# Three parts of 24, 24 and 16 token tiles become 16, 28 and 20 in the expert layers of a GNN and MoE kernel

## The chip, the cores and the metric

The kernel runs on one core of one Trainium2 chip, as one launch. The metric is the device time of that launch in microseconds (us). The other seven cores are idle.

## What is computed

Eight layers change `x` (32 graphs of 256 nodes, 128 features, so 8192 tokens) one after the other, each as `x = x + layer(layernorm(x), ...)`. Four are graph layers, one is a slice attention layer, and three are mixtures of experts, which are all that the change touches:

```
# L0_ffn: 16 experts, each token goes to its 2 best
hidden = silu(x @ w1[e]) * (x @ w2[e]);  out = sum over the 2 best of weight * (hidden @ w3[e])
# L1_ffn: 8 experts, the best one only, with a capacity; nan and inf are replaced at the end
y = relu(x @ w1[e] + b1[e]) @ w2[e] + b2[e];  out = nan_to_num(y * prob * kept)
# L2_ffn: 8 experts, the 2 best, weights by a softmax over the two scores
out = sum over the 2 best of weight * (relu(x @ W1[e].T + b1[e]) @ W2[e].T + b2[e])
```

Everything is fp32.

## The kernel before

`x` stays in SBUF as 64 tiles of 128 tokens. Each layer is a stage with a barrier of all engines at both ends, and each engine runs the program that is written for it, in that order; engines meet by semaphores. `expert_block` is called three times: as `glu` (L0, names `glu_*` in the profile), as `top1` (L1) and as `top2` (L2); the profile writes `top_*` for both of the last.

An expert stage has three phases.

1. **Routing.** The 64 tiles are taken in three parts, `PARTS`. VectorE runs `moments(p)` (statistics), `normalise(p)`, `choose(p)` (which experts, from the logits), `assign(p)` (a row number for each token in a list sorted by expert, L771 for the rows; then the weights; then the table of experts of the sorted tiles, L791). Its order is moments and normalise of parts 0 and 1, choose and assign of 0, moments and normalise of 2, choose and assign of 1, then of 2. TensorE transposes y in groups of four tiles, makes the logits, and counts the chosen tokens (`count(p)`, L558 and L559) for `assign(p)`. ScalarE copies the transposed groups (`keep_y_t`), takes the square roots (`root_of`) and the exponentials (`exp_of`).
2. **The loop over sorted tiles.** GpSimd sends the tiles of a part to their rows of `sorted_in` in HBM by indirect DMAs (L511), `top` of them for each tile (`top` is 2, or 1 in `top1`), as soon as the rows of that part are known; it sends all three parts before anything else. A part has `top * tiles + E` sorted tiles (`Q[p]`), whatever the data, so the loop has `QT` = 176 iterations in `glu`, 88 in `top1`, 152 in `top2`, before and after. `load(m)` on SyncE reads two sorted tiles; the first load of a part waits until all sends of that part have landed. Each iteration transposes a tile, multiplies it up and down, and `out(n)` on VectorE (L811 or L813) writes the result; SyncE stores pairs to `sorted_out`. All engines enter the loop only after the tables of all three parts (`table_ready, 3`).
3. **Bringing the rows back.** Once all sorted tiles of a part are stored, GpSimd gathers them, tile by tile in the order of tokens (L522), `top` indirect DMAs for a tile, into a ring of `RING = 8` tiles; from the ninth tile on each gather waits until VectorE has added the tile eight before. VectorE adds: `combine(j)` (L817, L822, and statistics at L827), or in `top1` a guarded sum in four steps for four tiles (L844 to L865). The additions of parts 0 and 1 are written into the loop:

```
for p in range(len(PARTS) - 1):
    since = n - (Q0[p] + Q[p]) - 4
    if not guard and since >= 0 and since % 3 != 2 and since // 3 * 2 + since % 3 < PARTS[p]:
        combine(ended)
        ended += 1
```

So two tiles are added in three iterations (in `top1` one step in each iteration), from the fourth iteration behind the end of the part. Iteration `n` writes `out(n - 1)` first and adds then. What is left, the last part above all, is added behind the loop (in `top1` this includes what part 1 didn't reach). VectorE waits in line: an addition whose rows are not back yet holds up `hidden` and `out` behind it.

Of the kernel before, what the change touches and what calls it, by code (L numbers as in the profile page):

```python
# [348 lines left out]
                loop(dve, turn)  # L349


PARTS = (24, 24, 16)
STARTS = tuple(sum(PARTS[:p]) for p in range(len(PARTS)))
LARGEST = max(PARTS)
ROUTED = 4
GROUPS_OF = tuple(n // ROUTED for n in PARTS)
FIRST_GROUP = tuple(t // ROUTED for t in STARTS)
GROUPS_ROUTED = TILES // ROUTED
# [5 lines left out]
def expert_block(nc, core, name, w_up, w_down, gate_w, gate_b, b_up=None, b_down=None, top=2, capacity=None, guard=False, room=None, late=None):  # L364
# [3 lines left out]
    gated = b_up is None  # L368
    HC = w_down.shape[1] // P
    Q = [top * n + E for n in PARTS]  # L370
    Q0 = [sum(Q[:p]) for p in range(len(PARTS))]
    QT = sum(Q)
    BIG = 1e30
    MAGIC = float(2 ** 23)
    assert all(q % TURNS == 0 for q in Q) and QT * P <= ROWS_MAX
    with Stage(nc, name) as st:
        gw = st.sb("gate_w", [P, E])
        gb = st.sb("gate_b", [P, E])
# [17 lines left out]
        row = st.sb("row_before_tile", [1, QT])  # L396
        not_first = {n: st.sb(f"not_first{n}", [P, E, n]) for n in sorted(set(PARTS))}
        ones = st.sb("ones", [P, E])
# [59 lines left out]
        with st.block() as block:  # L458
# [67 lines left out]
            def _(pe):  # L526
# [15 lines left out]
                def route(p, count_at):  # L542
                    first = FIRST_GROUP[p]
                    if p >= 2:
                        pe.wait_ge(picked, p - 1)
                    for n in range(first, first + GROUPS_OF[p]):
                        if n - first == count_at:
                            count(p - 1)
                        y_transposed(n)
                        if n > first:  # L550
                            logit_products(p, n - 1)
                    logit_products(p, first + GROUPS_OF[p] - 1)
# [32 lines left out]
                pe.wait_ge(gate_loaded, 32)  # L585
                route(0, None)
                pe.wait_ge(upto_ready, 1)
                route(1, 3)
                route(2, 2)
                count(2)  # L590
                pe.wait_ge(weights, 16 * weight_loads)
# [17 lines left out]
            def _(act):  # L609
                def keep_y_t(n):  # L610
                    act.wait_ge(y_t_ps, n + 1)
                    if n >= 2:
                        act.wait_ge(logits_ps, n - 1)
                    nc.scalar.copy(y_t[n % 2][:], ps_t[n % 2][:]).then_inc(y_t_ready, 1)

                def exp_of(p):
                    act.wait_ge(exp_in, p + 1)
                    if top == 2:
                        nc.scalar.activation(gap[:, 0:PARTS[p]], gap[:, 0:PARTS[p]], ACT.Exp).then_inc(exp_out, 1)
                    else:  # L620
                        nc.scalar.activation(wide[0][:, 0:PARTS[p] * E], wide[0][:, 0:PARTS[p] * E], ACT.Exp).then_inc(exp_out, 1)
# [26 lines left out]
                def root_of(k, a, b):  # L648
                    act.wait_ge(variance, k + 1)
                    nc.scalar.activation(root[:, a:b], root[:, a:b], ACT.Sqrt).then_inc(rooted, 1)  # L650

                root_of(0, 0, STARTS[1])
                for n in range(4):
                    keep_y_t(n)
                root_of(1, STARTS[1], STARTS[2])
                for n in range(4, FIRST_GROUP[2]):
                    keep_y_t(n)
                exp_of(0)
                root_of(2, STARTS[2], TILES)
                for n in range(FIRST_GROUP[2], GROUPS_ROUTED):  # L660
                    keep_y_t(n)
                exp_of(1)
                exp_of(2)
                act.wait_ge(weights, 16 * weight_loads)
                act.wait_ge(table_ready, 3)
# [19 lines left out]
            def _(dve):  # L685
# [108 lines left out]
                def copy_w(n):  # L794
                    if n >= 2:
                        dve.wait_ge(up_done, n - 1)
                    v.tensor_copy(w_here[n % 2][:], wu[:, bass.ds(expert[n] * UP, UP)]).then_inc(w_ready, 1)
# [101 lines left out]
                for n in range(QT):  # L899
                    if not gated and n % TURNS == 2 and n + 2 < QT:  # L900
                        expert.update(experts_at(dve, n + 2))
                    if gated and n + 1 < QT:
                        hidden(n + 1)
                    if not act_copies and n + 2 < QT:
                        copy_w(n + 2)
                    if n >= 1:
                        out(n - 1)
                    for p in range(len(PARTS) - 1):
                        since = n - (Q0[p] + Q[p]) - 4
                        if not guard and since >= 0 and since % 3 != 2 and since // 3 * 2 + since % 3 < PARTS[p]:  # L910
                            assert ended == STARTS[p] + since // 3 * 2 + since % 3
                            combine(ended)
                            ended += 1
                        if guard and since >= 0 and since < PARTS[p]:
                            assert ended == STARTS[p] + since
                            guarded(ended // 4, ended % 4)
                            ended += 1
# [1935 lines left out]
```

## Time and profile before

| | us |
|---|---|
| time, median of 3 runs (range) | 3327.93 (3327.89 to 3328.71) |
| time of the profiled execution | 3329.38 |
| span of the profiled execution | 3327.8 |
| `glu` stage, routing to last addition | about 198 to 644 |
| `top1` stage | about 865 to 1159 |
| `top2` stage | about 1845 to 2289 |
| busy over the span: TensorE / VectorE / ScalarE / GpSimd | 2548.8 / 1968.1 / 1349.2 / 882.6 |

Busy times of engines are sums over stages that have different limits; a stage is read from its own stretch of the trace. A row of the timeline gives start, duration, engine, line, operation, `out<-in`, and in brackets the idle time of the engine before it and who ended it. An indirect DMA shows as the time GpSimd needs for it, not as that of the transfer.

### The profile page before, as it was taken

The numbers are of one execution on the slowest core, as the hardware profiler recorded it, in microseconds if no ns is written. First come the engines' busy times: TensorE is split into PE (matmuls) and PEld (weight loads), VectorE is DVE, ScalarE is ACT, GpSimd is POOL, SyncE is SP. The second block draws the span as 40 slices with busy tenths as digits, with TensorE's granted clock in tenths as the row PEclk, the third lists the DMA queues.
The fourth block names the chain that finished last, engine by engine and source line by source line (L and its number), as shares of the span: only waits on it lengthen the run. The fifth ranks groups of instructions, "written<-read, shape, count | busy, mean of one in ns | idle before, by whom it ended". The sixth has DMA issues, their size and how long they took to land. (4 is left out here: it accounts for less than half of the span.)

```text
span 3327.8 us, 59314 instructions
## 1 busy us (share of the span) xinstructions
PE 2548.8 (77%) x17102; PEld 2169.4 (65%) x17102; DVE 1968.1 (59%) x7147; ACT 1349.2 (41%) x3993; POOL 882.6 (27%) x880
## 2 busy tenths in 40 slices
PE   5864999156589489999999659993662998958877
PEld 4663988155489377777777659992551774447777
DVE  5675455343635868888888833554556992246623
ACT  3422776111169352222222136662542662224333
POOL 0117755300163400000000276455321330032100
PEclk9966999577589799999999579996765998968799
DMA  4331444200434223333331223332100221000044
GB/s 127 125 120 70 138 118 118 71 0 0 114 92 129 71 86 104 106 116 125 123 130 55 75 90 113 100 104 65 42 23 11 95 97 40 0 16 0 0 125 132
DMA packets 249451, 271.82 MB, mean 82 GB/s; under 512 B 41332, under 2 KB 202100, under 8 KB 249204
## 3 DMA queue, kind: packets, MB, share of 16 engines
q1 hardware_dynamic: 227444, 222.67, 21.3%
q0 software_dynamic: 21760, 46.18, 4.6%
q8 instruction: 116, 1.90, 0.2%
q14 instruction: 131, 1.07, 0.1%
HBM read 183.81 MB, written 81.27 MB: 80 GB/s over the span
## 5 line engine op out<-in xcount | busy, mean ns | idle before, releaser
L644 ACT ACTIVATE top_hidden<-top_ps_up,top_b_up 128x128 f32<-128x128 f32 x960 | 274.4, 369 | 101.4 <-PE top_ps_up L573 95.5
L1512 PE MATMUL _scan_ps_reset_candidate<-x,ident 128*128 128x256 f32 (+1 forms) x822 | 262.4, 404 | 1.8 <-PEq L84 1.8
L573 PE MATMUL top_ps_up<-top_rows_t,top_w_up_here 128*128 128x128 f32 x1920 | 257.2, 278 | 0.7 <-ACT top_rows_t L627 0.5
L581 PE MATMUL top_ps_out<-top_w_down,top_hidden 128*128 x1920 | 253.5, 275 | 2.5 <-ACT top_hidden L644 1.5
L522 POOL DMA_INDIRECT top_rows_back<-sorted_out,top_slot x192 | 189.5, 987 | 204.8 <-DMA sorted_out<-top_out 122.5
L500 POOL IOTA top_expert_number_int<- 128x8 int32 x2 | 0.3, 137 | 902.0 <-POOLq L84 902.0
L573 PEld LDWEIGHTS top_ps_up<-top_rows_t,top_w_up_here 128*128 128x128 f32 x1920 | 236.4, 194 | 1.8 <-ACT top_rows_t L627 1.5
L581 PEld LDWEIGHTS top_ps_out<-top_w_down,top_hidden 128*128 128x128 f32 x1920 | 233.5, 192 | 3.3 <-issue 3.3
L813 DVE TENSOR_TENSOR top_out<-top_ps_out,top_b_down 128x128 f32<-128x128 f32 x240 | 69.4, 289 | 224.2 <-PE top_ps_out L581 224.2
L573 PE MATMUL glu_ps_up<-glu_rows_t,glu_w_up_here 128*128 128x128 f32 x1408 | 190.1, 279 | 5.0 <-DVE glu_hidden L803 3.9
L573 PEld LDWEIGHTS glu_ps_up<-glu_rows_t,glu_w_up_here 128*128 128x128 f32 x1408 | 173.3, 194 | 7.0 <-ACT glu_rows_t L627 4.2
L1626 ACT ACTIVATE recur_scan_reset<-_scan_ps_reset_candidate 128x32 f32<-128x32 f32 x256 | 50.5, 197 | 265.9 <-PE _scan_ps_reset_candidate L1512 265.9
L522 POOL DMA_INDIRECT glu_rows_back<-sorted_out,glu_slot x128 | 122.4, 956 | 106.3 <-DMA sorted_out<-glu_out 68.2
L803 DVE TENSOR_TENSOR glu_hidden<-glu_silu,glu_ps_up 128x256 f32<-128x256 f32 x176 | 73.6, 418 | 127.3 <-ACT glu_silu L639 125.2
L511 POOL DMA_INDIRECT sorted_in<-glu_y,glu_slot x128 | 125.8, 983 | 83.7 <-DVE glu_slot L771 45.3
L511 POOL DMA_INDIRECT sorted_in<-top_y,top_slot x128 | 125.7, 982 | 77.3 <-issue 38.7
L1512 PEld LDWEIGHTS _scan_ps_reset_candidate<-x,ident 128*128 128x128 f32 x822 | 128.2, 195 | 8.2 <-issue 6.6
L1512 PEld LDWEIGHTS _scan_ps_reset_candidate<-recur_scan_reset_sum,recur_scan_wh 128*128 128x128 f32 x512 | 76.1, 188 | 84.5 <-DVE recur_scan_reset_sum L1658 84.5
L261 PE MATMUL power_ps_c<-power_cur,power_a_t 128*128 128x128 f32 (+1 forms) x768 | 106.3, 287 | 25.7 <-DMA power_a_t<-in_adj_t 17.3
L1630 ACT ACTIVATE recur_scan_candidate<-_scan_ps_reset_candidate 128x32 f32<-128x32 f32 x256 | 50.5, 197 | 169.0 <-PE _scan_ps_reset_candidate L1512 169.0
L261 PEld LDWEIGHTS power_ps_c<-power_cur,power_a_t 128*128 128x128 f32 x768 | 92.3, 193 | 40.3 <-DMA power_a_t<-in_adj_t 22.9
L632 ACT COPY glu_w_up_here<-glu_w_up 128x512 f32 x176 | 109.4, 622 | 10.9 <-DVEq L792 10.6
(490 smaller groups left out, 6732.4 us busy)
## 6 DMA issues: line engine op xcount, KB each, us to landing
recur_adj_adj<-adj_band_scaled SPq DMA_DIRECT2D x32, 896.0 KB, 4.5
slice_weights<-make_sw SPq DMA_DIRECT2D x32, 512.0 KB, 2.6
spread_sw<-slice_weights SPq DMA_DIRECT2D x32, 512.0 KB, 3.6
recur_scan_push_adj<-in_push_adj SPq DMA_DIRECT2D x62, 256.0 KB
top_rows<-sorted_in SPq DMA_DIRECT2D x120, 128.0 KB
sorted_out<-top_out SPq DMA_DIRECT2D x120, 128.0 KB
recur_adj_adj<-in_far_adj SPq DMA_DIRECT2D x28, 512.0 KB, 4.1
sorted_in<-zeros SPq DMA_DIRECT2D x16, 720.0 KB
```

The costliest lines, as they stand in the source:

```text
L261: last = nc.tensor.matmul(ps_c[s][h][:, 0:width], a_t[s][:, m, h * P:(h + 1) * P], cur[s][:, m, 0:width], start=m == 0, stop=m == HALVES - 1)
L511: nc.gpsimd.indirect_dma_start(core.sorted_in, bass.IndirectOffsetOnAxis(ap=slot[:, k, t:t + 1], axis=0), y(t), None).then_inc(sent[p], 16)
L522: nc.gpsimd.indirect_dma_start(back[:, t % RING, k, :], None, core.sorted_out[0:(Q0[p] + Q[p]) * P, :], bass.IndirectOffsetOnAxis(ap=slot[ ...
L573: last = nc.tensor.matmul(ps_u[n % 2][:, c * P:(c + 1) * P], w_here[n % 2][:, c * P:(c + 1) * P], g_t[n % 2][:], start=True, stop=True)
L581: last = nc.tensor.matmul(ps_o[n % 2][:, 0:D], hid[n % 3][:, c * P:(c + 1) * P], wd[:, bass.ds(expert[n] * (HC * D) + c * D, D)], start=c ...
L632: nc.scalar.copy(w_here[n % 2][:], wu[:, bass.ds(expert[n] * UP, UP)]).then_inc(w_ready, 1)
L644: last = nc.scalar.activation(hid[n % 3][:, c * P:(c + 1) * P], ps_u[n % 2][:, c * P:(c + 1) * P], ACT.Relu, bias=bu[:, bass.ds(expert[n] ...
L803: v.tensor_tensor(hid[n % 3][:], silu[n % 2][:], ps_u[n % 2][:, HC * P:2 * HC * P], ALU.mult).then_inc(hid_ready, 1)
L813: v.tensor_tensor(o[m % 2][:, n % 2, :], ps_o[n % 2][:, 0:D], bd[:, bass.ds(expert[n] * D, D)], ALU.add).then_inc(o_ready, 1)
L1512: return nc.tensor.matmul(out, lhs, rhs, start=start, stop=stop, skip_group_check=True)
L1626: a(r[:], part[:, 0, :, u, :], ACT.Sigmoid).then_inc(r_ready, 1)
L1630: a(cand[:], part[:, 1, :, u, :], ACT.Tanh).then_inc(cand_ready, 1)
```

## The change

The parts become 16, 28 and 20 tiles. The additions of part 0 begin 36 (`glu`), 26 (`top2`) or 12 (`top1`) iterations behind the end of the part, not 4; those of part 1 stay at 4. TensorE counts part 0 after one group of part 1 (three before), and ScalarE's groups, roots and exponentials are put in an order that fits.

```diff
-PARTS = (24, 24, 16)
+PARTS = (16, 28, 20)
...
+    first_adds_after = 36 if gated else 26 if top == 2 else 12
...
-                route(1, 3)
+                route(1, 1)
...
+                second, third = FIRST_GROUP[1:]
                 root_of(0, 0, STARTS[1])
-                for n in range(4):
-                    keep_y_t(n)
+                keep(0, second - 2)
                 root_of(1, STARTS[1], STARTS[2])
-                for n in range(4, FIRST_GROUP[2]):
-                    keep_y_t(n)
+                keep(second - 2, second + 1)
                 exp_of(0)
+                keep(second + 1, third - 2)
                 root_of(2, STARTS[2], TILES)
-                for n in range(FIRST_GROUP[2], GROUPS_ROUTED):
-                    keep_y_t(n)
+                keep(third - 2, third + 2)
                 exp_of(1)
+                keep(third + 2, GROUPS_ROUTED)
                 exp_of(2)
...
-                        since = n - (Q0[p] + Q[p]) - 4
+                        since = n - (Q0[p] + Q[p]) - (4 if p else first_adds_after)
```

`keep(a, b)` runs `keep_y_t` for the groups a to b-1. The sorted tiles of the parts (`Q`) go from 64, 64, 48 to 48, 72, 56 in `glu`, from 56, 56, 40 to 40, 64, 48 in `top2`, and from 32, 32, 24 to 24, 36, 28 in `top1`.

On GpSimd in `glu`, the sends of the three parts (L511 before, L512 after; the semaphore that the first of each part waits for goes by the name of an earlier owner) and the first gathers, before:

```order
30 L511 DMA sorted_in<-glu_y,glu_slot 23040x128 [waits power_rinv_ready]
31 L511 DMA sorted_in<-glu_y,glu_slot 23040x128 x47
32 L511 DMA sorted_in<-glu_y,glu_slot 23040x128 [waits power_rinv_ready]
33 L511 DMA sorted_in<-glu_y,glu_slot 23040x128 x47
34 L511 DMA sorted_in<-glu_y,glu_slot 23040x128 [waits power_rinv_ready]
35 L511 DMA sorted_in<-glu_y,glu_slot 23040x128 x31
36 L522 DMA glu_rows_back<-sorted_out,glu_slot 128x128 [waits glu_out_stored0,glu_out_stored1]
```

The same place of the changed kernel:

```order
30 L512 DMA sorted_in<-glu_y,glu_slot 23040x128 [waits power_rinv_ready]
31 L512 DMA sorted_in<-glu_y,glu_slot 23040x128 x31
32 L512 DMA sorted_in<-glu_y,glu_slot 23040x128 [waits power_rinv_ready]
33 L512 DMA sorted_in<-glu_y,glu_slot 23040x128 x55
34 L512 DMA sorted_in<-glu_y,glu_slot 23040x128 [waits power_rinv_ready]
35 L512 DMA sorted_in<-glu_y,glu_slot 23040x128 x39
36 L523 DMA glu_rows_back<-sorted_out,glu_slot 128x128 [waits glu_out_stored0,glu_out_stored1]
```

48, 48 and 32 sends have become 32, 56 and 40.

On TensorE in `glu`, from the last transposes of part 0's routing on, where `glu_ps_y_t` is a transposed group and `glu_ps_out<-glu_any_chosen` is the count of part 0, before:

```order
32 L532 MATMUL glu_ps_y_t<-ident,glu_y 128x128 x4
33 L539 MATMUL glu_ps_up<-glu_gate_w,glu_y_t 128x16 x4
34 L532 MATMUL glu_ps_y_t<-ident,glu_y 128x128 x4
35 L539 MATMUL glu_ps_up<-glu_gate_w,glu_y_t 128x16 x8
36 L532 MATMUL glu_ps_y_t<-ident,glu_y 128x128 x8
37 L539 MATMUL glu_ps_up<-glu_gate_w,glu_y_t 128x16 x4
38 L532 MATMUL glu_ps_y_t<-ident,glu_y 128x128 x4
39 L539 MATMUL glu_ps_up<-glu_gate_w,glu_y_t 128x16 x4
40 L558 MATMUL glu_ps_out<-glu_any_chosen,ones 128x384
41 L559 MATMUL glu_ps_out<-glu_any_chosen,glu_minus_behind 128x384
```

And of the changed kernel:

```order
30 L533 MATMUL glu_ps_y_t<-ident,glu_y 128x128 x4
31 L540 MATMUL glu_ps_up<-glu_gate_w,glu_y_t 128x16 x8
32 L533 MATMUL glu_ps_y_t<-ident,glu_y 128x128 x4
33 L559 MATMUL glu_ps_out<-glu_any_chosen,ones 128x256
34 L560 MATMUL glu_ps_out<-glu_any_chosen,glu_minus_behind 128x256
35 L533 MATMUL glu_ps_y_t<-ident,glu_y 128x128 x4
36 L540 MATMUL glu_ps_up<-glu_gate_w,glu_y_t 128x16 x4
37 L533 MATMUL glu_ps_y_t<-ident,glu_y 128x128 x4
```

The count of part 0 has two groups fewer ahead of it, and six groups of part 1 behind it, not three.

On VectorE in `glu`, from `out(67)` on, which is the first row of each piece, where L817 and L822 are additions, before:

```order
358 L811 TENSOR_SCALAR glu_out<-glu_ps_out 128x128
359 L817 SCALAR_TENSOR_TENSOR x<-glu_rows_back,glu_weight,x 128x128
360 L803 TENSOR_TENSOR glu_hidden<-glu_silu,glu_ps_up 128x256
361 L811 TENSOR_SCALAR glu_out<-glu_ps_out 128x128
362 L817 SCALAR_TENSOR_TENSOR x<-glu_rows_back,glu_weight,x 128x128
363 L822 SCALAR_TENSOR_TENSOR x<-glu_rows_back,glu_weight,x 128x128
```

And of the changed kernel, where the first addition now stands behind row 391, which is `out(83)`:

```order
359 L816 TENSOR_SCALAR glu_out<-glu_ps_out 128x128
360 L808 TENSOR_TENSOR glu_hidden<-glu_silu,glu_ps_up 128x256
361 L816 TENSOR_SCALAR glu_out<-glu_ps_out 128x128
362 L808 TENSOR_TENSOR glu_hidden<-glu_silu,glu_ps_up 128x256
...
391 L816 TENSOR_SCALAR glu_out<-glu_ps_out 128x128
392 L822 SCALAR_TENSOR_TENSOR x<-glu_rows_back,glu_weight,x 128x128
```

The work is the same; it stands 16 iterations later.

## Rows read from the trace of the kernel before

**Rows 1.** Busy time of glu's loop, and of top2's loop and tail
```profile
core 0: us, PE busy (x) PEld busy (x) DVE busy (x) ACT busy (x) POOL busy (x), PEclk, DMA share, GB/s
317.00:595.00 278.00, 259.85 (x2256) 254.96 (x2254) 142.19 (x490) 202.33 (x518) 162.21 (x169) 0.99 0.44 122
...
1956.00:2240.00 284.00, 283.87 (x2545) 283.68 (x2544) 131.35 (x440) 194.51 (x746) 163.66 (x169) 1.00 0.38 109
2240.00:2289.00 49.00, 0.00 (x0) 0.00 (x0) 16.15 (x60) 0.26 (x1) 30.43 (x32) 0.53 0.18 46
```

**Rows 2.** Timeline of the start of glu, all engines, in order of time
```profile
200.38 4.53 DVE L708 BATCH_NORM_STATS2 parts<-x 128x6 f32<-128x128 f32 x23
...
226.08 0.56 DVE L724 TENSOR_TENSOR glu_logits<-glu_ps_up,glu_gate_b 128x384 f32<-128x384 f32 x1
...
243.49 0.19 DVE L771 TENSOR_SCALAR glu_slot<-glu_slot_float 128x48 uint32<-128x48 f32 x1
...
278.65 0.42 DVE L724 TENSOR_TENSOR glu_logits<-glu_ps_up,glu_gate_b 128x256 f32<-128x256 f32 x1
...
291.93 0.34 DVE L771 TENSOR_SCALAR glu_slot<-glu_slot_float 128x32 uint32<-128x32 f32 x1
...
294.79 0.17 DVE L791 TENSOR_SCALAR glu_expert_of_tile<-glu_tile_expert 1x48 uint32<-1x48 f32 x1
...
305.29 0.97 POOL L511 DMA_INDIRECT sorted_in<-glu_y,glu_slot  x1 [0.30 <-issue]
...
311.04 0.69 PE L565 MATMUL glu_ps_rows<-ident,glu_rows 128*128 128x128 f32 x2 [24.25 <-DMA glu_rows<-sorted_in]
...
317.25 0.28 DVE L811 TENSOR_SCALAR glu_out<-glu_ps_out 128x128 f32<-128x128 f32 x1
```

**Rows 3.** The same of the start of top2
```profile
1883.50 0.19 DVE L771 TENSOR_SCALAR top_slot<-top_slot_float 128x48 uint32<-128x48 f32 x1
1886.93 0.18 DVE L776 TENSOR_SCALAR top_best<-top_gap 128x24 f32<-128x24 f32 x1 [3.24 <-ACT top_gap L619]
...
1924.83 0.17 DVE L791 TENSOR_SCALAR top_expert_of_tile<-top_tile_expert 1x40 uint32<-1x40 f32 x1
...
1949.21 0.69 PE L565 MATMUL top_ps_rows<-ident,top_rows 128*128 128x128 f32 x2 [29.92 <-DMA top_rows<-sorted_in]
...
1955.81 0.29 DVE L813 TENSOR_TENSOR top_out<-top_ps_out,top_b_down 128x128 f32<-128x128 f32 x1 [1.50 <-PE top_ps_out L581]
```

**Rows 4.** The same of the start of top1, VectorE alone
```profile
898.06 0.55 DVE L751 TENSOR_TENSOR_SCAN top_place<-top_not_first,top_ps_out 128x192 f32<-128x192 f32 x1 [3.96 <-PE top_ps_out L559]
...
906.11 0.35 DVE L780 TENSOR_REDUCE top_best<-top_wide 128x24 f32<-128x192 f32 x1 [2.38 <-ACT top_wide L621]
...
948.72 0.29 DVE L813 TENSOR_TENSOR top_out<-top_ps_out,top_b_down 128x128 f32<-128x128 f32 x1 [8.24 <-PE top_ps_out L581]
```

**Rows 5.** Stretches of glu's loop, L811 (out) alone, columns as above
```profile
317.20:413.90 96.70, 18.12 (x64) 1.00 0.45 136
419.00:479.70 60.70, 10.21 (x36) 1.00 0.50 129
521.90:585.20 63.30, 10.21 (x36) 0.97 0.47 125
```

**Rows 6.** What L817 waits for in glu's loop: us, times
```profile
  DMA glu_rows_back<-sorted_out,glu_slot: 28.5, 22
```

**Rows 7.** Gathers (L522) of glu's part 1; sends (L511) in top2
```profile
519.10:579.30 60.20, 45.84 (x48) 0.97 0.48 127
...
1946.00:2049.00 103.00, 78.73 (x80) 0.96 0.40 119
```

**Rows 8.** Timeline of top1's tail: first step of two groups
```profile
1134.47 0.68 DVE L844 TENSOR_TENSOR top_rows_back<-top_rows_back,top_weight 128x512 f32<-128x512 f32 x1
...
1141.61 0.68 DVE L844 TENSOR_TENSOR top_rows_back<-top_rows_back,top_weight 128x512 f32<-128x512 f32 x1
```

**Rows 9.** The group of VectorE's weight copies, over the span
```profile
L797 DVE COPY top_w_up_here<-top_w_up 128x512 f32 x152 | 65.0, 429 | 34.9 <-PE top_ps_up L573 27.7 <-issue 6.6 <-DVE top_expert_of_tile L791 0.5
```

More of the change, by code:

```diff
@@ L650, in root_of, with keep @@
                     nc.scalar.activation(root[:, a:b], root[:, a:b], ACT.Sqrt).then_inc(rooted, 1)
+                def keep(a, b):
+                    for n in range(a, b):
+                        keep_y_t(n)
+                second, third = FIRST_GROUP[1:]
                 root_of(0, 0, STARTS[1])
-                for n in range(4):
-                    keep_y_t(n)
+                keep(0, second - 2)
                 root_of(1, STARTS[1], STARTS[2])
-                for n in range(4, FIRST_GROUP[2]):
-                    keep_y_t(n)
+                keep(second - 2, second + 1)
                 exp_of(0)
+                keep(second + 1, third - 2)
                 root_of(2, STARTS[2], TILES)
-                for n in range(FIRST_GROUP[2], GROUPS_ROUTED):
-                    keep_y_t(n)
+                keep(third - 2, third + 2)
                 exp_of(1)
+                keep(third + 2, GROUPS_ROUTED)
                 exp_of(2)
```

## Prediction, made before the changed kernel was run

> **What bounds the kernel now.** I read the busy times by stretch first. The loop of `top2` is TensorE from end to end (283.87 of 284 us), that of `glu` is not quite (259.85 of 278), and behind it stands a tail of 49 us in which TensorE does nothing and GpSimd's 32 gathers are the chain [rows 1]; that of `glu` is the same from 595 to 644. So an expert stage is routing, a gap, a loop, a tail, and only the loop's TensorE work can't be moved.
>
> Then the timelines of the starts. In `glu` all three tables are ready at 294.96, but TensorE's first transpose of sorted rows is at 311.04, after 24.25 us of idleness that ended with the load of rows; that load follows the last send of part 0, which GpSimd ends at 306.26 [rows 2]. In `top2` the tables are ready at 1925.00 and TensorE waits until 1949.21 [rows 3]. So in both the 48 sends of part 0 end the gap. In `top1`, with half the sends, the first `out` comes 8.24 us behind VectorE's last routing work: routing ends it there, and VectorE had waited 3.96 us for the count and 2.38 us for an exponential [rows 4].
>
> Last the loop of `glu`. 64 iterations without additions took 96.70 us, 1.511 each. The 36 iterations with part 0's additions took 60.70, those with part 1's 63.30, where 36 x 1.511 = 54.4 would do [rows 5]. VectorE waited 28.5 us there for rows coming back [rows 6]. GpSimd needs 60.20 us for 48 gathers [rows 7], 1.254 each, 2.51 a tile, and VectorE asks for a tile every 1.5 x 1.511 = 2.27 us. It starts when the ring is nearly empty, so it falls to GpSimd's pace: lost 6.3 and 8.9 us. In `top2` an iteration takes 284/151 = 1.88 us on the mean (there are 151 steps from the first `out` to the last), a tile is asked for every 2.8 us, and TensorE never stands: nothing to gain in that loop.
>
> **The change in glu.** *Start.* Part 0 has 16 tiles. VectorE prepares 44 tiles, not 48, ahead of `choose(0)`; 48 took 25.9 us (200.2 to 226.08), so about 1.8 less after 0.4 for one more mask. From logits to rows of `sorted_in` 24 tiles took 226.08 to 243.68 = 17.6, 16 tiles 278.65 to 292.27 = 13.6 [rows 2]: 4.0 less. The rows are known at 243.7 - 1.8 - 4.0 = 237.9. The 48 sends took 62.6 us up to 306.26; 32, with 1.0 to begin and 1.28 each, end at 279.9, and their rows are loaded by 285. The tables don't come sooner by that: VectorE's work is linear in tiles and their sum is the same. It is spared about 1 us of waiting for the first exponential, which now comes early, and pays 0.4: ready at 294.4. So the gap now ends with the tables. From tables to first `out`: 0.8 for the table's registers, 1.1 for two weight copies on ScalarE, then what stood between 311.04 and 317.25 less overlap, together about 7.8 (the 8.24 of `top1` is the nearest row [rows 4]). First `out` at 302.2, where it was at 317.25: **-15.0** (bounds -13.5 to -16).
>
> *Loop.* Part 0's additions begin at `out(83)`, 302.2 + 83 x 1.511 = 427.6. GpSimd has sent all by 237.9 + 1 + 128 x 1.28 = 402.7, part 0 was stored long before, and the ring of 8 is full 20 us later. The 8 tiles of lead shrink by 0.24 us a tile over 16 tiles: VectorE never waits, so 6.3 is saved. Part 1 has 28 tiles and still begins at 4: it goes at GpSimd's pace, 8.9 becomes 8.9 + 4 x 0.24 = 9.9. The net is **-5.3** (-3 to -7).
>
> *Tail.* 40 gathers, not 32: 8 x 1.254 = **+10.0**. It is hidden by nothing, as GpSimd can't begin before the last sorted tile is stored. Together -10.3.
>
> **The change in top2.** Rows of part 0: the same 1.8, and for `choose` and `assign` half of `glu`'s 4.0, as there are 8 experts and not 16: known at 1883.69 - 1.6 - 2.0 = 1880.1. 32 sends end at 1922.0. TensorE began 1949.21 - 1945.9 = 3.3 behind the last send (1883.69 + 0.8 + 48 x 1.28 = 1945.9), so now at 1925.3. Tables: 1925.00 less the 3.24 of waiting for the exponential [rows 3], about 1921.8, and 0.8 on: 1922.6, so sends still end the gap, narrowly. **-23.9** (-22 to -25). Loop 0: GpSimd is done sending at 2044, part 0's additions begin 66 iterations behind a first `out` at 1931.9, at 2055, and part 1's end before the loop does. Tail **+10.0**. Together -13.9.
>
> Part 1's sends must be covered by the loop of part 0, which is now 40 iterations, not 56: 56 sends from 1922.0 end at 1994, and their first load is wanted about 34 iterations behind 1931.9, at 1996, and would not hold TensorE until about 1999. Margin 5 us. In `glu` they end at 352 and are wanted at 367.
>
> **The change in top1.** The count of part 0 has two groups fewer ahead of it, so 2.9 of the 3.96 go, and the 2.38, less 0.3 for the mask and 0.8 for logits of 28 tiles that come late behind six groups: **-4.2** at the first `out`. In the loop part 0 no longer waits for its rows: -0.8. Of part 1, 24 of 28 tiles fit, so 4 + 20 are left for the tail, not 4 + 16: one group of four more at 1141.61 - 1134.47 = 7.14 us [rows 8], **+7.1**. Together +2.1.
>
> **Sum.** -10.3 - 13.9 + 2.1 = -22.1 us. The profiled execution took 3329.38 (span 3327.8); the median of the runs is 1.45 lower. So the profile of the changed kernel should show a span near 3305.7, and the median is 3327.9 - 22.1 = 3305.8, said as 3306.
>
> **A rule against it.** While VectorE copied weights, 80 sends of `top2` took 103 us, 1.288 each [rows 7], against 1.28 ahead of the loop: the copies cost them nothing to speak of. The Trainium skill, "SBUF — State Buffer", section "SBUF: two separate sides", says that a VectorE copy of fp32 from SBUF to SBUF locks GpSimd out of the port by which it writes descriptors. By the rule each send would wait out such copies, and the row would show it; it does not, so the rule sets no term, and stands as the first rival.
>
> **Rivals.**
> 1. *Part 1's sends come late in top2.* A weight copy stands in every iteration of 1.88 us. If each of the 38 copies beside those 56 sends held GpSimd for its own 0.43 us [rows 9], they would end 16 us later, 11 beyond the margin, and TensorE would stand for 11: 3317. Against it: the pace of [rows 7]. 7 in 100.
> 2. *The moved additions still wait in glu,* because GpSimd starts late or the ring's handshake costs more. Then 6.3 is not saved: 3312. Against it: at 427.6 the ring has been full for 5 us. 10 in 100.
> 3. *The other side: the start isn't ended by the sends.* If something else ends it (tables, logits of 28 tiles behind the count, table loads of ScalarE), only the tails and the small gains remain: +27.1 in tails, -0.6 and -3 of earlier tables, -4.2, -6.1 in loops, so +13: 3341. The three starts bring 43 us in my sum; the kernel gets slower when they bring less than 21. Against it: the gaps of 24.25 and 29.92 us on TensorE ended with the rows' load, with the tables long ready. 4 in 100 for all stages, and 4 for one alone; in `top2` that gives back 20 us: 3326.
> 4. *More is gained:* part 1 in `glu` loses less than 9.9, or tails overlap more. 3298. 5 in 100.
>
> **How the numbers follow.** My forecast has 70 in 100, with its own range of 3301 to 3311: bounds of 1.5 on either side for `glu`'s start, 2 for its loop, 1.5 for `top2`, 2 for `top1`. Rivals 2 and 4 lie at its edges; with them and the near half of rival 1 the range is 3298 to 3316. A measurement of this kernel can tell about 0.2%, 6.7 us, from no change. Slower by more: rival 3 in all stages, 0.04. Same: rival 3 in one, 0.04. Faster: the rest, 0.92.
>
> **What would show it.** In `glu`, rows of part 0 known at 238, tables at 294, TensorE's wait of 24.25 down to about 8 and ended by the table; first `out` at 302; no waiting of additions between 427 and 463, and at GpSimd's pace after that. In `top2`, first `out` at 1932 less what was gained before, iterations of about 1.89 all through, no stop at the fortieth. Tails of 59 us with 40 gathers each; in `top1` one group more. It is wrong if the gap in front of a loop stays, if TensorE stops at a part's first row, or if a tail grows by more than its gathers.

## The result, and the profile after

The changed kernel takes 3307.85 us (median of 3 runs, 3307.23 to 3307.9) where the kernel before took 3327.93: a ratio of 0.9932, 95% interval 0.9918 to 0.9946. Its profiled execution has a span of 3305.6 us, 22.2 less than before; 22.1 was said. In a later round of runs, where the kernel before took 3333.21, it gave 0.993 (0.9916 to 0.9943).

The three expert stages, each measured from its first statistics to the last reciprocal of its tail (start: up to the first `out`, which in `top1` and `top2` includes an address step 0.1 us ahead of the row shown; loop: from there to the end of the last `out`; tail: the rest):

| us | start | loop | tail | stage |
|---|---|---|---|---|
| `glu` before | 117.05 | 278.14 | 48.29 | 443.48 |
| `glu` after | 101.03 | 270.73 | 58.35 | 430.11 |
| `top1` before | 83.11 | 169.09 | 40.61 | 292.82 |
| `top1` after | 78.62 | 169.65 | 47.74 | 296.02 |
| `top2` before | 109.53 | 284.60 | 48.20 | 442.33 |
| `top2` after | 86.36 | 284.60 | 58.23 | 429.20 |

That is -13.4, +3.2 and -13.1; all the rest of the program, which the change doesn't touch, differs by +1.1 in sum. So -22.2.

The windows of the changed kernel that answer to [rows 1], `glu`'s loop and tail, then `top2`'s (columns as there):

```profile
300.00:570.00 270.00, 259.76 (x2254) 253.44 (x2252) 138.71 (x478) 202.47 (x518) 162.53 (x169) 1.00 0.44 126
571.00:630.00 59.00, 0.00 (x0) 0.00 (x0) 19.22 (x71) 0.26 (x1) 38.04 (x40) 0.51 0.18 47
1922.00:2207.00 285.00, 284.60 (x2552) 284.40 (x2550) 129.43 (x429) 195.57 (x748) 170.26 (x177) 1.00 0.38 110
2207.00:2266.00 59.00, 0.00 (x0) 0.00 (x0) 19.18 (x72) 0.26 (x1) 38.03 (x40) 0.53 0.18 47
```

TensorE does the same work in `glu`'s loop in 7.4 us less (the table), `top2`'s loop is TensorE's as it was, and both tails have grown with GpSimd's gathers, from 32 to 40.

The start of `glu` after, a row of the timeline each, against [rows 2]:

```profile
236.19 0.18 DVE L776 TENSOR_SCALAR glu_slot<-glu_slot_float 128x32 uint32<-128x32 f32 x1
...
291.20 0.18 DVE L796 TENSOR_SCALAR glu_expert_of_tile<-glu_tile_expert 1x56 uint32<-1x56 f32 x1
...
292.18 0.66 PE L566 MATMUL glu_ps_rows<-ident,glu_rows 128*128 128x128 f32 x2 [9.83 <-DVEq L797]
...
300.22 0.28 DVE L816 TENSOR_SCALAR glu_out<-glu_ps_out 128x128 f32<-128x128 f32 x1
```

TensorE's idle time ahead of its first sorted rows was 24.25 us and ended with their load; now it is 9.83 and ends with VectorE's queue at the tables. The start of `top2` after, against [rows 3]:

```profile
1869.30 0.18 DVE L776 TENSOR_SCALAR top_slot<-top_slot_float 128x32 uint32<-128x32 f32 x1
...
1911.48 0.22 DVE L796 TENSOR_SCALAR top_expert_of_tile<-top_tile_expert 1x48 uint32<-1x48 f32 x1
...
1915.15 0.69 PE L566 MATMUL top_ps_rows<-ident,top_rows 128*128 128x128 f32 x2 [9.79 <-DMA top_rows<-sorted_in]
...
1922.53 0.29 DVE L818 TENSOR_TENSOR top_out<-top_ps_out,top_b_down 128x128 f32<-128x128 f32 x1 [1.98 <-PE top_ps_out L582]
```

Here the rows' load still ends the gap, 3.4 us behind the tables, but the gap has gone from 29.92 us to 9.79. Of `top1`, against [rows 4], the wait for the count and the first `out` on VectorE:

```profile
877.87 0.42 DVE L756 TENSOR_TENSOR_SCAN top_place<-top_not_first,top_ps_out 128x128 f32<-128x128 f32 x1 [1.09 <-PE top_ps_out L560]
...
929.24 0.29 DVE L818 TENSOR_TENSOR top_out<-top_ps_out,top_b_down 128x128 f32<-128x128 f32 x1 [8.79 <-PE top_ps_out L582]
```

The wait of 3.96 us is 1.09, and no step there waits for an exponential any more.

`glu`'s loop, `out` (L816) alone, in three stretches: ahead of all additions, beside those of part 0, beside those of part 1. They answer to [rows 5].

```profile
300.20:420.10 119.90, 22.70 (x80) 1.00 0.46 139
426.30:461.30 35.00, 6.53 (x23) 1.00 0.42 116
486.80:557.90 71.10, 11.94 (x43) 1.00 0.48 130
```

23 iterations in 35.0 us are 1.52 each: part 0's additions now cost nothing. The 42 from `out(123)` to `out(165)` took 71.0, 7.6 more than at 1.51. What the additions (L822) and the gathers (L523) of part 1 waited for:

```profile
L822 DVE SCALAR_TENSOR_TENSOR x<-glu_rows_back,glu_weight,x x44: 341/351/355, 426.6 to 555.8; 128x128 f32<-128x128 f32 x44
its engine sat idle before it (us, times) until:
  DMA glu_rows_back<-sorted_out,glu_slot: 23.2, 24
```

```profile
L523 POOL DMA_INDIRECT glu_rows_back<-sorted_out,glu_slot x56: 947/952/1074, 483.7 to 552.9; - x56
its engine sat idle before it (us, times) until:
  DMA sorted_out<-glu_out: 33.6, 1
  issue: 13.7, 45
  DVE x L827: 3.0, 10
```

56 gathers from 483.7 to 552.9 are 1.258 each, 2.52 a tile; VectorE would ask for one in 2.27. So part 1 goes at GpSimd's pace, as before.

Last, the tail of `top1` (first step of a group of four), against [rows 8]:

```profile
1129.81 0.68 DVE L849 TENSOR_TENSOR top_rows_back<-top_rows_back,top_weight 128x512 f32<-128x512 f32 x1
1136.95 0.68 DVE L849 TENSOR_TENSOR top_rows_back<-top_rows_back,top_weight 128x512 f32<-128x512 f32 x1
```

The groups are 7.14 us apart as they were, and there is one more: 40.61 became 47.74.

### The profile page after: what moved, and what is told of

It reads as the page before. It is cut to its first block and busy times, and to the rows that moved or that the text cites. A ratio compares the mean times of both kernels' runs of the same rounds, so it can differ in the third digit from the quotient of the medians.

```text
span 3305.6 us, 59320 instructions
## 1 busy us (share of the span) xinstructions
PE 2545.1 (77%) x17102; PEld 2164.5 (65%) x17102; DVE 1968.4 (60%) x7153; ACT 1350.8 (41%) x3993; POOL 880.0 (27%) x880
## 5 line engine op out<-in xcount | busy, mean ns | idle before, releaser
L523 POOL DMA_INDIRECT top_rows_back<-sorted_out,top_slot x192 | 185.3, 965 | 206.2 <-DMA sorted_out<-top_out 108.6
L523 POOL DMA_INDIRECT glu_rows_back<-sorted_out,glu_slot x128 | 122.3, 955 | 98.4 <-DMA sorted_out<-glu_out 53.3
L512 POOL DMA_INDIRECT sorted_in<-glu_y,glu_slot x128 | 126.8, 991 | 77.8 <-DVE glu_slot L776 39.4
L512 POOL DMA_INDIRECT sorted_in<-top_y,top_slot x128 | 125.7, 982 | 73.4 <-issue 38.7
```

The lines of the kernel that those rows point to most:

```text
L512: nc.gpsimd.indirect_dma_start(core.sorted_in, bass.IndirectOffsetOnAxis(ap=slot[:, k, t:t + 1], axis=0), y(t), None).then_inc(sent[p], 16)
L523: nc.gpsimd.indirect_dma_start(back[:, t % RING, k, :], None, core.sorted_out[0:(Q0[p] + Q[p]) * P, :], bass.IndirectOffsetOnAxis(ap=slot[ ...
```

## The experiments

The theory: two things bring the time, neither of them enough by itself. Fewer tiles in part 0 let the sends end sooner, which ended the gap in `glu` and `top2`; the later additions stop VectorE from waiting for GpSimd. A third of the edit, the order on TensorE and ScalarE, was given only the waits ahead of the tables. The rivals: the delay is of no account, the parts alone do it, or the order alone. Ratios are against the kernel before on the same chip; stages are read from one profiled execution each.

**The parts without the delay.**

```diff
-    first_adds_after = 36 if gated else 26 if top == 2 else 12
+    first_adds_after = 4
```

> The parts and the orders of the change, but the additions of part 0 begin 4 iterations behind it in all three stages. My theory (GpSimd sends all 128 tiles before it gathers one, and VectorE waits in line): in glu the addition at out(51), about 377, waits for a gather that can't begin before 403, so about 31 us are lost, and 4 more at GpSimd's pace; in top2 the one at out(43), 2004, waits for 2035, 36 us; about 2 in top1. Time near 3381. Rival (the delay only saves the 6 us of glu's ring, the parts do the rest): 3314.

Measured: 3377.76 us, ratio 1.0136 (1.0119 to 1.0153): slower than before. Starts and tails are those of the changed kernel; `glu`'s loop is 303.28 us (+32.6) and `top2`'s 322.51 (+37.9). The additions (L822) in `glu`'s loop, then in `top2`'s, in this kernel:

```profile
L822 DVE SCALAR_TENSOR_TENSOR x<-glu_rows_back,glu_weight,x x44: 343/352/378, 408.1 to 589.2; 128x128 f32<-128x128 f32 x44
its engine sat idle before it (us, times) until:
  DMA glu_rows_back<-sorted_out,glu_slot: 65.0, 37
```

```profile
L822 DVE SCALAR_TENSOR_TENSOR x<-top_rows_back,top_weight,x x44: 343/343/354, 2072.0 to 2271.7; 128x128 f32<-128x128 f32 x44
...
  DMA top_rows_back<-sorted_out,top_slot: 36.9, 2
```

With a part 0 of 16 tiles its sorted tiles are done while GpSimd still sends parts 1 and 2. An addition put right behind them stands in VectorE's line and holds up every `out` behind it: the first waits 28.9 us in `glu`, where the others then go at GpSimd's pace, and 35.2 us in `top2`. So the delay is worth 70 us to these parts, and not just the 6.3 that the prediction gave it.

**The delay without the parts**, in `glu` alone:

```diff
-                        since = n - (Q0[p] + Q[p]) - 4
+                        since = n - (Q0[p] + Q[p]) - (32 if gated and p == 0 else 4)
```

> The kernel before, parts 24, 24, 16, with one edit: in glu the additions of part 0 begin 32 iterations behind it. My theory: only the 6.3 us that VectorE lost there at GpSimd's pace go, starts and tails stay: 3321.5 (ratio 0.998). Rival (the loss comes from the additions as such, VectorE being too busy in these iterations, and moves along with them): 3328.

Measured: 3325.68 us, ratio 0.9981 (0.9971 to 0.9991). `glu`'s loop is 270.43 us for 278.14. The other two stages, which this edit leaves alone, came out 1.8 and 1.3 us longer, so single microseconds of one stage should not be leaned on. The waits of the additions (L817 there) fell from 28.5 us to 18.8, all of them part 1's:

```profile
L817 DVE SCALAR_TENSOR_TENSOR x<-glu_rows_back,glu_weight,x x48: 341/345/360, 463.4 to 575.9; 128x128 f32<-128x128 f32 x48
its engine sat idle before it (us, times) until:
  DMA glu_rows_back<-sorted_out,glu_slot: 18.8, 18
```

So `glu`'s loop is 7.7 us shorter with the delay and the old parts; about 1 of these is the clock (see the section on the sizes below).

**New parts and delay, the order of before** on TensorE (`route(1, 3)`) and ScalarE:

```diff
-                route(1, 1)
+                route(1, 3)
...
-                keep(0, second - 2)
+                for n in range(4):
+                    keep_y_t(n)
```

> The change, with the order of TensorE's count (after three groups) and of ScalarE's copies, roots and exponentials put back. My theory (tables end the gaps of glu and top1, sends that of top2 by a little): the waits for the first exponential come back, 1.0 in glu, 2.4 in top1, 3.2 in top2 of which 0.8 reach the loop, and 2.9 of the wait for the count in top1, so about 6.5 slower than the change: 3314. Rival (sends end all three gaps and the order is only tidiness): 3308.

Measured: 3326.34 us, ratio 0.9986 (0.9977 to 0.9996): nearly all of the gain is gone, against 6.5 us expected. That is 12 us beyond the time expected. The rows are from the timeline of this kernel, `glu` first, then `top1`'s wait for the count, then `top2`:

```profile
243.13 0.17 DVE L782 TENSOR_SCALAR glu_best<-glu_gap 128x16 f32<-128x16 f32 x1 [5.32 <-ACT glu_gap L620]
...
887.26 0.42 DVE L757 TENSOR_TENSOR_SCAN top_place<-top_not_first,top_ps_out 128x128 f32<-128x128 f32 x1 [1.09 <-PE top_ps_out L560]
...
1888.14 0.38 DVE L782 TENSOR_SCALAR top_best<-top_gap 128x16 f32<-128x16 f32 x1 [6.57 <-ACT top_gap L620]
...
1932.05 0.29 DVE L797 TENSOR_SCALAR top_expert_of_tile<-top_tile_expert 1x48 uint32<-1x48 f32 x1
1932.94 0.66 PE L566 MATMUL top_ps_rows<-ident,top_rows 128*128 128x128 f32 x2 [7.08 <-DVEq L798]
```

In the old order, `exp_of(0)` stands on ScalarE behind all groups of part 1, which are seven now and were six, and a part 0 of 16 tiles wants it sooner. VectorE waits 5.3, 5.75 and 6.57 us for it in the three stages, and 2.3 and 2.8 for the second one in `top1` and `top2`. The tables of all parts come 5.5, 8.5 and 8.6 us later, and now they end the gap in all three stages, `top2` too, so each microsecond counts. The stages are 7.0 (2.3 of it in the loop), 7.8 and 5.3 us longer than in the changed kernel, 20.1 in sum. It is the order on ScalarE that counts: VectorE waits for the count of part 0 as long as in the changed kernel (2.01 us in `glu`, 1.09 in `top1`, 1.21 in `top2`), though TensorE's order is the old one here.

**The order alone**, with the parts and the delay of before:

```diff
-PARTS = (16, 28, 20)
+PARTS = (24, 24, 16)
...
-                        since = n - (Q0[p] + Q[p]) - (4 if p else first_adds_after)
+                        since = n - (Q0[p] + Q[p]) - 4
```

> The kernel before, parts 24, 24, 16 and additions at 4, with only the new order of the count and of ScalarE's work. My theory: the sends of 24 tiles end the gaps of glu and top2, so earlier tables bring nothing there (at most 0.5 by earlier rows); in top1 the tables end it, so about 5 us come from there: 3323. Rival (tables or the order end every gap, the parts matter by the rows of part 0 alone): 3319 or less.

Measured: 3327.13 us, ratio 0.9988 (0.9978 to 0.9997). Only `top1` gained, 4.6 us; `glu` and `top2` are 0.8 and 1.5 us longer. The wait for the count in `top1` is 1.50 us here, for 3.96 before, so either half of the edit, the smaller part 0 or TensorE's order, is enough to take most of it away. The end of the tables and the first transpose of rows in `glu` and in `top2`, from this kernel's timeline:

```profile
294.62 0.17 DVE L795 TENSOR_SCALAR glu_expert_of_tile<-glu_tile_expert 1x48 uint32<-1x48 f32 x1
312.14 0.69 PE L565 MATMUL glu_ps_rows<-ident,glu_rows 128*128 128x128 f32 x2 [25.52 <-DMA glu_rows<-sorted_in]
```

```profile
1919.09 0.17 DVE L795 TENSOR_SCALAR top_expert_of_tile<-top_tile_expert 1x40 uint32<-1x40 f32 x1
1948.70 0.69 PE L565 MATMUL top_ps_rows<-ident,top_rows 128*128 128x128 f32 x2 [35.12 <-DMA top_rows<-sorted_in]
```

In `top2` the tables came 4.5 us sooner and TensorE only waited longer (35.12 for 29.92): what ends that gap is the rows, that is the sends. The order is worth nothing to 24 tiles there and 5 to 8 us to 16.

**Three more edits, a stage each.** `second_adds_after` replaces the 4 of part 1's additions. `piece` counts loads for the stage behind `top1`, which SyncE issues in `top1`'s loop; with `- 4` they go out four pairs of tiles later.

```diff
+    PARTS = (16, 32, 16) if top == 2 and not gated else (16, 28, 20)
+    second_adds_after = 12 if gated else 4
...
-                    piece = 2 * (m - Q0[-1] // 2)
+                    piece = 2 * (m - Q0[-1] // 2 - 4)
```

> Three edits to the changed kernel, one in each stage, each read from its own stage of the trace. (a) glu: part 1's additions start 8 iterations later (12 instead of 4 behind its gathers). The additions stood 7.6 us in VectorE's way because they came as fast as the gathers landed. If that is the cause, the loop of glu goes from 270.7 to about 263 us, and its tail stays at 58.3, since part 1 is then done by the loop's last iteration or nearly so. The rival, that the ring of rows read back paces it wherever the additions stand, leaves the loop at 270 or lengthens the tail by what is left over. (b) top1: the late adjacency loads go out four pairs of iterations later. If these loads hold up part 1's first gather, the loop of top1 goes from 169.6 to about 168.2 (its figure before: 169.1); if not, it stays at 169.6. (c) top2: parts of 16, 32 and 16 tiles. The tail has four tiles less: 58.2 less 10.0 is 48.2, and some 2 us more for the additions that the loop did not reach; the 64 sends of part 1 take longer (64 x 1.27 = 81 us) than the loop of part 0 does (40 iterations at 1.78 is 71), so TensorE stops for 4 to 10 us between the parts; tables up to 3 us later behind more routing of part 1. Net of top2 -3.5, from -7 to +3. In sum 3307.9 - 7.6 - 1.4 - 3.5 = 3295, or against the kernel before 0.990; by the rivals 3307 (0.994).

Measured: 3309.55 us, ratio 0.9934 (0.9917 to 0.995). In `glu` the loop is 265.89 us for 270.73, with no wait left on an addition. `top1`'s loop is 167.73 for 169.65; but a run below without the edit had 166.61 and one with it 169.31, so it shows nothing. `top2` is the miss: +9.1 us, not -3.5. Its first transpose of part 1 in this kernel:

```profile
1993.57 0.44 PE L572 MATMUL top_ps_rows<-ident,top_rows 128*128 128x128 f32 x1 [6.76 <-DMA top_rows<-sorted_in]
```

The stop of TensorE came as expected (6.8 us, and 9.6 on the loop with the refilling), but the tail fell by only 2.5 of the 10.0 us. It still holds 40 gathers (L529), 8 of them of part 1, which GpSimd had not reached when the loop ended: 57 from 2141.7 to 2212.7 is all it can issue there.

**Another three:** `glu` in parts of 16, 32, 16; `top1` in 28, 20, 16; weight copies of `top2` on ScalarE.

```diff
+    PARTS = (28, 20, 16) if guard else (16, 32, 16) if gated else (16, 28, 20)
+    first_adds_after = 36 if gated else 26 if top == 2 else 4
+    second_adds_after = 8 if gated else 4
...
-        act_copies = gated or guard
+        act_copies = True
```

> Three edits to the changed kernel, one in each stage. (a) glu: parts of 16, 32 and 16 tiles with part 1's additions 8 iterations behind its gathers' place: the tail falls by 10.0 to 48.3, the loop of 270.7 falls by 3 to 8, and the 64 sends of part 1 end before part 0's iterations do, since an iteration of glu is 3.3 us; about -15. (b) top1: parts of 28, 20 and 16 tiles. The tail falls from 47.7 by 4 tiles of 1.78 twice over to about 33.5, the start has 12 tiles more to send than with 16; if the start is ended by the sends of part 0, 12 x 1.27 = 15.2 longer, and if by routing, as before, less. The start was 83.1 with 24 tiles and 78.6 with 16, so 28 tiles give 83 to 88: +4.9, and top1 in all -9. (c) top2: the weight copies on ScalarE rather than on VectorE. By the view that VectorE's copies lock GpSimd out, the sends of part 1 beside them go faster (from 1.288 us each to under 1.2) and the loop gets shorter by 2 or more; by the view of the trace, that they do nothing to the sends, the pace stays at 1.27 to 1.29 and the loop at 284.6 within 0.5. In sum 3307.9 - 15 - 9 = 3284, against the kernel before 0.987; if the moves only trade places, 3300 (0.992).

Measured: 3326.48 us, ratio 0.9989 (0.9978 to 1.0001), far from the 3284 expected. The stages gained a little: `glu` 426.32 (-3.8), `top1` 293.69 (-2.3), `top2` 429.57 (+0.4). Two terms were oversized: the tail of `glu` fell by 2.4, with 41 gathers in it, for the same reason as above, and that of `top1` by 7.7, where I had counted its four tiles twice. What is left, some 18 us, lies in the last stage of the program, and is taken up below.

For the first rival of the prediction the two kernels' sends (L512 and L518) in `top2`'s loop, 67 of them, with VectorE's weight copies beside them (the changed kernel) and without (this one):

```profile
L512 POOL DMA_INDIRECT sorted_in<-top_y,top_slot x67: 963/967/1203, 1949.1 to 2033.8; - x67
```

```profile
L518 POOL DMA_INDIRECT sorted_in<-top_y,top_slot x67: 963/967/980, 1945.4 to 2029.3; - x67
```

That is 1.283 us a send beside the copies and 1.271 without. The loop is 284.60 us either way, so the copies cost the sends 1%, not their own duration. They do leave a trace: four of the 67 sends took 1.02 to 1.20 us beside the copies, where none took over 0.98 without. The Trainium skill ("SBUF — State Buffer", section "SBUF: two separate sides") says that GpSimd can't write descriptors while VectorE makes an fp32 copy within SBUF. A few longer sends agree with it in kind; that each send would wait out a copy of 0.43 us [rows 9], as the first rival had it, is not what these rows show.

**The two edits of `glu` and `top1` that looked best, alone**, beside the changed kernel itself:

```diff
+    second_adds_after = 12 if gated else 4
...
-                        since = n - (Q0[p] + Q[p]) - (4 if p else first_adds_after)
+                        since = n - (Q0[p] + Q[p]) - (second_adds_after if p else first_adds_after)
...
-                    piece = 2 * (m - Q0[-1] // 2)
+                    piece = 2 * (m - Q0[-1] // 2 - 4)
```

> The two edits that gained in the profile of the run before, on the changed kernel and alone: in glu, part 1's additions 12 iterations behind their gathers' place instead of 4 (stage 430.1 to 424.1 there), in top1 the late adjacency loads four pairs of iterations later (296.0 to 294.2). top2 as in the changed kernel. If the gains stay: 3307.9 - 6.0 - 1.8 = 3300, against the kernel before 0.9917, against the changed kernel 0.9976. The rival is that the last stage of the program then runs at a lower granted clock, as it did in the run with three stages edited (10 to 18 us longer): 3310 or more.

> The changed kernel itself, unedited, on the same chip as the others, so that their gains are read against it: 0.9935 of the kernel before, within 0.9925 to 0.9945; glu 430.1, top1 296.0 and top2 429.2 us, and the granted clock 1.0 in the last stage.

Measured: 3298.59 us, ratio 0.9895 (0.988 to 0.991), and for the changed kernel 3307.82, 0.993 (0.9916 to 0.9943). It is the fastest kernel of the study. `glu`'s loop is 265.24 us against 270.90. The additions (L823) wait for nothing any more, and the windows of the two loops, this kernel first, show what it brought:

```profile
L823 DVE SCALAR_TENSOR_TENSOR x<-glu_rows_back,glu_weight,x x44: 340/343/347, 431.1 to 564.3; 128x128 f32<-128x128 f32 x44
its engine sat idle before it (us, times) until:
```

```profile
303.20:568.50 265.30, 255.56 (x2253) 252.57 (x2252) 139.91 (x479) 202.20 (x518) 162.72 (x169) 1.00 0.45 128
```

```profile
301.50:572.40 270.90, 256.87 (x2254) 253.00 (x2252) 139.63 (x479) 202.55 (x518) 163.05 (x170) 1.00 0.44 126
```

TensorE's idle time in the loop went from 14.0 to 9.7 us. The loops differ by 5.7 us, the profiled spans by 4.7 and the medians by 9.2; the edit explains the first two. `top1` is 295.44 us against 295.09: the later loads brought nothing.

**The slow last stage.** Four kernels looked for what it comes with. One is the kernel of three edits less those in `top1`; one has the two best edits and `top1` in 28, 20 and 16; one has the two best and the ScalarE copies; one has `glu` in 16, 32, 16 and nothing else changed but its additions.

> The kernel with three stages edited, less its edits in top1 (parts back to 16, 28 and 20 tiles, first additions after 12). That kernel was 18 us longer than its three stages say, all of it in the last 140 us, where the granted clock fell from 1.0 to 0.83 to 0.91 again and again. Theory A: it hangs on when the last stage starts, or what the chip did just before, so that another sum of stage times brings the clock back: glu -3.8 us, the others unchanged, 3304, ratio 0.9923. Theory B: it comes with the weight copies on ScalarE in top2 or with the 32 tiles in glu (another layout of memory): 3320 or more, ratio 0.997 or more, with the same clock of 0.83 to 0.91 at the end.

> The two edits that gained, and in top1 parts of 28, 20 and 16 tiles besides (alone they gave the stage 293.7 instead of 296.0; with the late loads as well, if the two add, 292 to 293). Gains adding: 3307.9 - 6.0 - 3.5 = 3298, ratio 0.9912. If the edit of top1 is what sets the last stage's clock down: 3315 or more, and the stages still as said.

> The kernel with the two edits that gained, plus one: in top2 the weight copies are on ScalarE instead of VectorE. The stage itself is the same length either way (429.6 against 429.2 us). If this edit is what the slow last stage comes with, the last 140 us run at a clock of 0.83 to 0.91, and the time is 3315 or more (ratio 0.996); if not, 3299 as without it (ratio 0.990) and the clock stays at 1.0.

> The kernel of the run before without the top1 edits, less the ScalarE copies: the changed kernel with glu alone in parts of 16, 32 and 16 tiles and part 1's additions after 8. If the parts of glu are what the slow last stage comes with, the last 140 us run at 0.83 to 0.91, and the time is 3318 or more (ratio 0.996); if the ScalarE copies are, the clock stays at 1.0 and the time is 3307.9 - 4 to 6 = 3303 (ratio 0.991).

Measured, in this order: 3328.2 us (0.9993, 0.9973 to 1.0013); 3300.82 (0.991, 0.9895 to 0.9925); 3303.19 (0.9908, 0.9886 to 0.993); 3309.57 (0.993, 0.9911 to 0.9949). Windows of 100 us in the recurrent stage and of 120 us in the last stage, first of the one with 3328.2, then of the changed kernel. The profiled execution of the first took 3345.25 us, one of three in ten above 3340:

```profile
1538.70:1638.70 100.00, 99.58 (x523) 81.30 (x523) 66.43 (x382) 21.90 (x108) 0.00 (x0) 0.73 0.28 96
3203.40:3323.40 120.00, 97.50 (x734) 94.64 (x732) 36.55 (x93) 38.43 (x71) 9.01 (x12) 0.89 0.40 127
```

```profile
1546.50:1646.50 100.00, 99.13 (x668) 76.52 (x668) 82.90 (x484) 27.93 (x138) 0.00 (x0) 1.00 0.36 126
3165.60:3285.60 120.00, 101.04 (x879) 97.71 (x879) 43.00 (x112) 43.74 (x82) 10.68 (x14) 1.00 0.47 149
```

The same code gets through 734 matmuls in 120 us at a granted clock of 0.89, the 2.4 GHz level with stretches at 1.2, and through 879 at 1.00. From the end of `top2` to the end of the program this kernel's profile is 24 us longer than the changed kernel's, and that of the kernel of three edits 18, which is the whole miss there. The stretch of the recurrent stage, 523 matmuls at 0.73 for 668 at 1.00, costs the first another 22 us. Neither theory holds as it was put: the edit of `top1` is not its cause (3300.82 with it), nor are the ScalarE copies alone, nor the parts of `glu` alone. Both kernels that have it have both of these edits. (The kernel with the parts of `glu` alone gained 3.4 us in that stage and still missed its 3303: 3 to 4 us of that are in the stages between.) A kernel with that pair and nothing else was not run; whether it hangs on the pair, or on when the last stage starts, stays open. The edit of `top1` by itself is worth nothing that can be told: 294.16 us for the stage against 295.09, and 3300.82 against 3298.59 in all.

## Why the prediction was right, and where its sizes were off

In the main the mechanism was as forecast: sends in `top2`, tables in `glu`, part 0's additions free, tails by their gathers. That the sum of -22.1 met the span's -22.2 so closely is luck: `glu` came out 3.1 us better than said, `top2` 0.8 and `top1` 1.1 worse, and the rest of the program 1.1 longer, and these made up for one another.

- *`glu`'s start:* -15.0 said, -16.0 measured. The gap now ends with the tables, as said. They ended at 291.4, not 294.4; 1 us of that is a stage that began sooner, and 0.8 the multiplications of `assign`, which I took as linear in tiles (below); the rest was not followed up. From tables to the first `out` it took 8.8 us, not 7.8. One row was read a send too early: the 48th send of before ended at 307.5, not at 306.3, so the sends in `glu`'s routing go at 1.33 us each and not 1.28. The 32 sends of after took 44.2 us and not 42.0; as the tables end the gap, that cost nothing here.
- *`glu`'s loop:* -5.3 said, -7.4 measured. Part 0's share of 6.3 holds (the delay alone gave 7.7 with the old parts, clock included). The mis-sized term is part 1's: 9.9 us said, 7.6 measured. The pace of GpSimd was right (1.258 for 1.254), and 28 tiles that fall behind by 0.24 to 0.25 us each make 7 us. What was wrong is the 8.9 taken from before: it held one addition that waited 3.45 us (at 563.21), and behind that wait the granted clock fell. Two windows of before, with 37 matmuls in 5 us and then 48, which is 1.1 us:

```profile
565.00:570.00 5.00, 5.00 (x37) 5.00 (x36) 3.45 (x12) 2.83 (x8) 3.78 (x5) 0.75 0.36 102
570.00:575.00 5.00, 5.00 (x48) 5.00 (x47) 3.32 (x12) 4.04 (x11) 3.78 (x5) 1.00 0.50 137
```

  With the delay, in the changed kernel and in that of the delay alone, no addition waits longer than 2.4 us there, and the loop's granted clock is 1.00, for 0.99 before.
- *Tails:* +10.0, +7.1 and +10.0 said; 10.06, 7.13 and 10.03 measured.
- *`top2`'s start:* -23.9 said, -23.2 measured. Sends still end the gap, and the order alone, with tables 4.5 us sooner, moved nothing there.
- *`top2`'s loop:* 284.60 us before and after. The sends of part 1 came in time for TensorE, but with less than the 5 us of margin said: the sum left out that a send lands 2.2 us behind its issue, and SyncE's first load of part 1 already waited 0.5 us for them (issued at 1986.39). Four tiles more, 10.3 us of sends, stopped TensorE for 6.8, so the margin was nearer 3.
- *`top1`:* start -4.2 said, -4.5 measured, though not by the two groups fewer ahead of the count: with TensorE's old order the wait is the same 1.09 us; loop -0.8 said, +0.6 measured, of the size by which that loop differs between runs of one code (169.65 and 168.93); together +2.1 said, +3.2 measured.
- *The rivals:* the gap of before did end with the sends, and the moved additions do not wait. The rival of late sends in `top2` fell with the pace of 1.283 us beside VectorE's copies.

What the prediction did not see is how much rests on the two parts of the edit that it gave little. It gave the delay 6.3 us in `glu` and none in `top2`; without it the new parts cost 70 us more and the kernel is slower than before. It gave the order some microseconds of the start; without it 20 us are lost, all by the place of the exponentials on ScalarE. Neither changes the sum, as the whole edit was made, but a prediction of either half would have been wrong, as that of the old order was.

## What to carry to other kernels

When a first part is made smaller so that a pipeline starts sooner, whatever was placed by the old part's end must move too: here the consumer would have stood in line for 29 and 35 us behind a producer still busy with later parts, and the short part's exponential, wanted sooner than before, would have stood behind all seven groups of the next part. Place such work by when its input will be there, not by where the part ends, and let a lead build up ahead of a consumer that is faster than its producer. Once one cause of a gap is gone, look what is next to end it: a wait that was hidden (3 us under a gap of 30) then counts in full.

## What the runs showed of the hardware

- GpSimd issues most indirect DMAs of 128 rows in 0.95 to 0.97 us with 0.30 between two: one in 1.258 us for gathers, 1.27 to 1.28 for sends beside a loop (1.283 beside fp32 copies of VectorE, 1.271 without). In `glu`'s routing the pace is slower: the changed kernel's sends there, 32 from 239.3 to 280.9, are 1.34 us apart, and the longest took 1.354.

```profile
L512 POOL DMA_INDIRECT sorted_in<-glu_y,glu_slot x32: 963/968/1354, 239.3 to 280.9; - x32
```

  Those at 266.26 and 267.90, of 1.34 and 1.35 us, stand beside the two multiplications of `assign`. What makes them longer was not tried.
- VectorE's multiplication in `glu`'s `assign` isn't linear in tiles. On 24 tiles, before, and on 28, after:

```profile
240.04 1.10 DVE L769 TENSOR_TENSOR glu_wide<-glu_chosen,glu_place 128x384 f32<-128x384 f32 x1
```

```profile
265.76 0.98 DVE L774 TENSOR_TENSOR glu_wide<-glu_chosen,glu_place 128x448 f32<-128x448 f32 x1
```

  On 20 tiles it took 0.82 us and on 16 it took 0.59: 46 ns a tile on 24, 35 to 41 on the others. It runs twice a part: 5.6 us for 24, 24 and 16 tiles, 4.8 for 16, 28 and 20.
- The granted clock isn't set by the local work alone. The same loop of the last stage ran at 1.00 in twelve profiles and at 0.83 to 0.91 throughout in two, and a stretch of the recurrent stage at 0.73 with TensorE busy for 99.58 of 100 us. In the slow loop, TensorE also waits longer for VectorE at the head of each turn, 1.9 us where it is 1.4, and is busy for 97.50 of 120 us where it was 101.04. What sets it off wasn't found.
